# Moving the last batch's scatter, tile search and tables from the routers' blocks into the experts' blocks

### Which function is being tuned?

```python
x = x + attention(_layernorm(x), ...)      # 16 heads, causal
x = x + ffn(_layernorm(x), router_w, w1, w3, w2)
x = x + mamba(_layernorm(x), ...)          # 16 states, 512 steps
x = x + ffn(_layernorm(x), router_w, w1, w3, w2)

def ffn(x, router_w, w1, w3, w2):          # E = 8 experts, F = 512, K = 2
    top_vals, top_idx = jax.lax.top_k(x @ router_w, K)
    importance = softmax(top_vals)
    combine = sum_k(where(top_idx == e, importance, 0))
    gate = silu(einsum('th,ehf->etf', x, w1))
    up = einsum('th,ehf->etf', x, w3)
    expert_out = einsum('etf,efh->eth', gate * up, w2)
    return einsum('te,eth->th', combine, expert_out)
```

### Which lines change?

The last batch's scatter, the pad writes, the final tile search and its tables are issued in the experts' block. A first table is made earlier, from the rows of two batches (first mixture) or four (second), and serves the first 8 and the first 5 tiles of the experts' blocks. The first mixture's levels get one more at their head: the tiles that two batches fill completely, rounded down, as the second mixture already had. GpSimd waits for scatter, pads and second table before it loads the first tile that the first table doesn't serve.

```diff
+LEVELS = (1,) + DONE_AT
+HEAD_OF_ONE, HEAD_OF_TWO = 8, 5
 # attention block
-            way.finish_sp(sp)
             sp.wait_ge(kept, 16 * B)
...
             schedule(pool, norm, project, values, maxima, attend)
-            way.scatter(pool, B - 1, (B - 1) % 2)
...
+                if b == B - 1:
+                    way.find_tiles(dve, 1)
                 group(b, NH // 4 - 1)
+                if b == B - 1:
+                    way.read_tables(dve, O)
...
             way.find_pads(dve)
-            way.find_tiles(dve, len(DONE_AT))
-            way.read_tables(dve, misc[0])
...
                 turn_heads(b, NH // 4 - 1, more)
+                if b == B - 1:
+                    way.widen_tables(pe, O, 1)
...
-            way.widen_tables(pe, misc[0], 1)
 # Router
+    def scatter_last(self, pool, par):
+        self._tick(0)
+        for c in range(2):
+            for i in range(QT):
+                pool.indirect_dma_start(out=self.xs, out_offset=bass.IndirectOffsetOnAxis(ap=self.slot_now[par][:, c, i:i + 1], axis=0),
+                                        in_=self.xh[par][:, i, :], in_offset=None).then_inc(self.scattered, 16)
+
+    def last_landed(self, pool):
+        pool.wait_ge(self.scattered, 16 * 2 * QT * B)
+        pool.wait_ge(self.pads_in, 16 * E)
+        pool.wait_ge(self.tables_ready, 2)
+
     def finish_sp(self, sp):
...
-        sp.wait_ge(self.pads_in, 16 * E)
 # build_experts
                 for w, w_dram in zip(weights, weights_in):
                     sp.dma_start(w[:, e], w_dram[(e + loaded_first) % E].rearrange("(c p) f -> p c f", p=P)).then_inc(w_in, 16)
+                if e == 0:
+                    way.finish_sp(sp)
...
+            way.scatter_last(pool, (B - 1) % 2)
             for n in range(LB):
+                if n == head - LB:
+                    way.last_landed(pool)
                 turn_over(n, n, 0, 0 if n else None)
+            if head == 2 * LB:
+                way.last_landed(pool)
...
+            way.find_tiles(dve, levels, kept=False)
             gated(0, 0)
+            way.read_tables(dve, out_p[1], loaded_first, first + head)
...
                 pe.wait_ge(hT_ready, t + 1)
+                if isinstance(t, int) and t == 1:
+                    pe.wait_ge(way.tables_ready, 2)
...
             turn_x(1, 1, 1, 0)
+            way.widen_tables(pe, out_p[1], 2)
 # Mamba block
-            way2.finish_sp(sp)
...
-            way2.scatter(pool, B - 1, (B - 1) % 2)
...
                             way2.read_tables(dve, tile_u)
+                            way2.rotate_tables(dve, LOADED_FIRST, AHEAD_OF_TWO, AHEAD_OF_TWO + HEAD_OF_TWO)
...
             way2.find_pads(dve)
-            dve.wait_ge(t_known, INSIDE)
-            dve.wait_ge(t_out, INSIDE)
-            way2.find_tiles(dve, len(FULL_AT))
-            way2.read_tables(dve, pp, LOADED_FIRST)
...
-            way2.widen_tables(pe, pp, 2)
```

More of the change, by code:

```diff
@@ L194, in build_attention @@
         NW = 5
-        way.begin(sems, ctx, x, B, [misc[1], misc[0]], misc[0], attnT, level_at=DONE_AT)
+        way.begin(sems, ctx, x, B, [misc[1], misc[0]], misc[0], attnT, level_at=LEVELS)
         def schedule(eng, norm, project, values, maxima, attend):
@@ L791, in __init__ @@
         self.pads = sb("pads", [P, E], I32)
-        self.router_in, self.step_end, self.pads_ready, self.pads_in = (
+        NL = len(LEVELS)
+        self.xh = first.xh if first else [sb(f"xh{i}", [P, QT, HX]) for i in range(2)]
+        self.slot_now = first.slot_now if first else [sb(f"slot_now{i}", [P, 2, QT], I32) for i in range(2)]
+        self.tick = first.tick if first else sb("tick", [P, 2])
+        self.levels = first.levels if first else sb("levels", [P, NL, E])
+        self.tiles_to = first.tiles_to if first else sb("tiles_to", [P, 1 + NL, E])
+        self.cell = first.cell if first else {name: sb(f"cell_{name}", [P, NL, E])
+                                              for name in ("count", "ends", "starts", "off", "own")}
+        self.found = first.found if first else {name: sb(f"found_{name}", [P, 1]) for name in ("off", "expert", "none", "row", "shift")}
+        self.wide = self.tcmp[:, MTILES - 2 * MTILES // E:, :].rearrange("p a b -> p (a b)").rearrange("p (k t) -> p k t", k=2)
+        self.router_in, self.step_end, self.pads_ready, self.pads_in, self.cells_ready, self.tables_wide, self.tables_ready = (
             keep_sems.enter_context(nc.semaphore(f"{tag}_{name}"))
-            for name in ("router_in", "step_end", "pads_ready", "pads_in"))
+            for name in ("router_in", "step_end", "pads_ready", "pads_in", "cells_ready", "tables_wide", "tables_ready"))
+        self.plans, self.ends_done = 0, 1
         self.nc, self.eps, self.xs = nc, eps, xs
@@ L807, in rows_of, with begin @@
         return QT * (r % self.depth)
-    def begin(self, sems, ctx, x, depth, turn_banks, logit_bank, xT=None, level_at=(), full_first=False, count_bank=None):
+    def begin(self, sems, ctx, x, depth, turn_banks, logit_bank, xT=None, level_at=(), by_expert=False, count_bank=None):
         nc = self.nc
@@ L822, in begin @@
         self.count_bank = logit_bank if count_bank is None else count_bank
-        self.x, self.depth, self.level_at, self.full_first = x, depth, level_at, full_first
-        self.plans, self.ends_done = 0, 1
-        NL = len(level_at)
+        self.x, self.depth, self.level_at = x, depth, level_at
         self.stats_ = sb("stats", [P, QT, 6])
@@ L832, in begin @@
         self.shift = sb("shift", [P, QT])
-        self.xh = [sb(f"xh{i}", [P, QT, HX]) for i in range(2)]
         self.gap = sb("gap", [P, QT])
@@ L838, in begin @@
         self.lg = sb("lg", [P, QT, E])
-        self.lgT = sb("lgT", [E, S]) if full_first else None
+        self.lgT = sb("lgT", [E, S]) if by_expert else None
         self.top = [sb(f"top{c}", [P, QT]) for c in range(2)]
@@ L848, in begin @@
         self.slotf = sb("slotf", [P, 2, QT])
[L849 to L856, removed]
         self.stat_done = sem("stat_done")
@@ L878, in begin @@
         self.level_kept = sem("level_kept")
-        self.cells_ready = sem("cells_ready")
-        self.tables_wide = sem("tables_wide")
-        self.tables_ready = sem("tables_ready")
     def start_dve(self, dve):
@@ L965, in place @@
                                      self.free[:, :].rearrange("p (e a) -> p e a", a=1).to_broadcast([P, E, QT]), ALU.add))
-        if r in self.level_at:
-            nc.vector.tensor_copy(self.levels[:, self.level_at.index(r), :], self.run[:, :, QT - 1]).then_inc(self.level_kept, 1)
+        for i, at in enumerate(self.level_at):
+            if at == r:
+                nc.vector.tensor_copy(self.levels[:, i, :], self.run[:, :, QT - 1]).then_inc(self.level_kept, 1)
         then(nc.vector.tensor_copy(self.free[:, :], self.run[:, :, QT - 1]))
@@ L1010, in _then_end, with rotate_tables, then @@
         dve.wait_ge(self.step_end, self.ends_done)
+    def rotate_tables(self, dve, loaded_first, first, upto):
+        nc = self.nc
+        def then(ins):
+            self._then_end(dve, ins)
+        now = slice(first, upto)
+        then(nc.vector.tensor_scalar(self.tsum[:, now], self.tile_expert_f[:, now], float(loaded_first - E), -float(E), ALU.is_ge, ALU.mult))
+        then(nc.vector.tensor_tensor(self.tsum[:, now], self.tsum[:, now], self.tile_expert_f[:, now], ALU.add))
+        then(nc.vector.tensor_scalar(self.tile_expert[:, now], self.tsum[:, now], float(2 * E - loaded_first), None, ALU.add))
     def find_pads(self, dve):
@@ L1015, in find_pads, with find_tiles @@
         nc.vector.tensor_copy(self.pads[:, :], self.padf[:, :]).then_inc(self.pads_ready, 1)
-    def find_tiles(self, dve, NL):
+    def find_tiles(self, dve, NL, kept=True):
         nc = self.nc
@@ L1035, in find_tiles @@
         count, ends, starts, off, open_, own = (self.cell[name][:, 0:NL, :]
-                                                for name in ("count", "ends", "starts", "off", "open", "own"))
-        dve.wait_ge(self.level_kept, NL)
+                                                for name in ("count", "ends", "starts", "off", "count", "own"))
+        if kept:
+            dve.wait_ge(self.level_kept, NL)
         upto, before = self.tiles_to[:, 1:1 + NL, :], self.tiles_to[:, 0:NL, :]
@@ L1041, in find_tiles @@
         half = (P - 1) / (2.0 * P)
[L1042 to L1047, removed]
+        then(nc.vector.tensor_scalar(self.tiles_to[:, 1, :], self.tiles_to[:, 1, :], 1.0 / P, -half, ALU.mult, ALU.add))
+        if NL > 1:
+            then(nc.vector.tensor_scalar(self.tiles_to[:, 2:1 + NL, :], self.tiles_to[:, 2:1 + NL, :], 1.0 / P, half, ALU.mult, ALU.add))
         then(nc.vector.tensor_scalar(upto, upto, MAGIC, MAGIC, ALU.add, ALU.subtract))
@@ L1073, in find_tiles, with read_tables @@
                                 ALU.mult).then_inc(self.cells_ready, 1)
-    def read_tables(self, dve, bank, loaded_first=0):
+    def read_tables(self, dve, bank, loaded_first=0, first=0):
```

(30 more changed lines are left out.)

### Where does the old version spend its time?

One profiled execution on the slowest core, in us unless ns is written; L12 is line 12 of the kernel. 1 busy time (PEld: TensorE's weight loads), 2 busy tenths in 40 slices (PEclk: granted clock), 3 DMA queues, 4 the chain that ended last, 5 costly groups with the idle time before them and its releaser, 6 DMA issues. The chain is left out here.

```text
span 2302.4 us, 28630 instructions
## 1 busy us (share of the span) xinstructions
PE 1933.5 (84%) x8422; PEld 1069.7 (46%) x8423; DVE 1286.7 (56%) x2371; ACT 1035.9 (45%) x1829; POOL 737.6 (32%) x949
## 2 busy tenths in 40 slices
PE   2778878878888849957999898989798986599998
PEld 1334444445444426634455454444344543366665
DVE  4644654555545222211787888888897896222222
ACT  1134434334343412236677575867485763122222
POOL 0000110120101124424364554646343643344443
PEclk9689989989899969988999999999899998799999
DMA  4804053150440046355555555554245552642221
GB/s 145 164 2 93 20 112 67 46 112 31 81 93 30 29 161 173 46 151 167 152 150 158 149 163 149 157 155 128 87 148 151 157 164 67 207 119 42 46 44 22
DMA packets 173546, 249.62 MB, mean 108 GB/s; under 512 B 17872, under 2 KB 120592, under 8 KB 170256
## 3 DMA queue, kind: packets, MB, share of 16 engines
q1 hardware_dynamic: 142896, 203.64, 31.2%
q0 software_dynamic: 30528, 44.49, 9.9%
HBM read 188.21 MB, written 61.55 MB: 108 GB/s over the span
## 5 line engine op out<-in xcount | busy, mean ns | idle before, releaser
L2023 DVE TENSOR_TENSOR_SCAN ma_hs<-ma_dA,ma_dBx 128x1024 f32<-128x1024 f32 x128 | 310.1, 2423 | 0.0
L464 DVE TENSOR_REDUCE rowmax<-mx 128x1 f32<-128x384 f32 (+3 forms) x352 | 211.9, 638 | 149.6 <-PE mx L613 146.0
L392 ACT ACTIVATE probs<-sc 128x384 f32<-128x384 f32 (+1 forms) x384 | 184.1, 528 | 247.2 <-PE sc L644 245.4
L2188 PE MATMUL ma_yp<-ma_hC,cf 128*128 128x512 f32 x512 | 244.1, 599 | 0.0
L1344 DVE TENSOR_TENSOR f_hid<-f_gate,f_up_p 128x512 f32<-128x512 f32 x76 | 52.3, 688 | 302.1 <-PE f_up_p L1394 302.1
L2033 DVE TENSOR_TENSOR ma_hC<-ma_hs,ma_bC 128x1024 f32<-128x1024 f32 x128 | 155.8, 1217 | 87.6 <-issue 86.3
L611 PE MATMUL mx<-KS,QS 96*128 96x384 bf16 (+3 forms) x512 | 147.8, 335 | 66.4 <-DVE rowmax L464 58.5
L656 PE MATMUL O<-probs,V 128*32 128x512 f32 (+3 forms) x1024 | 161.8, 460 | 12.1 <-ACT probs L392 12.1
L1949 ACT ACTIVATE ma_dA<-ma_dt,ma_A 128x511 f32<-128x511 f32 x256 | 170.3, 715 | 0.3
L1185 POOL DMA_INDIRECT expert_rows_f<-f_xh,f_slot_now x128 | 141.3, 1104 | 44.3 <-issue 44.3
L2016 DVE TENSOR_TENSOR ma_dBx<-ma_dtx,ma_bB 128x1024 f32<-128x1024 f32 x128 | 153.9, 1203 | 1.5 <-PE ma_bB L2170 1.5
(11 more groups left out here) (276 smaller groups left out, 3527.5 us busy)
## 6 DMA issues: line engine op xcount, KB each, us to landing
ma_tw<-in_w_dram SPq DMA_DIRECT2D x204, 512.0 KB, 3.8
f_w<-in_w_dram SPq DMA_DIRECT2D x48, 512.0 KB, 5.1
qk_parts<-parts SPq DMA_DIRECT2D x8, 1536.0 KB, 6.1
f_xin<-expert_rows_f POOLq DMA_DIRECT2D x76, 132.5 KB, 2.4
ma_txin<-expert_rows_f SPq DMA_DIRECT2D x68, 132.5 KB, 3.9
QS<-qk_parts SPq DMA_DIRECT2D x16, 384.0 KB, 8.5
KS<-qk_parts SPq DMA_DIRECT2D x16, 384.0 KB, 10.3
QS<-qk_parts SPq DMA_DIRECT2D x16, 256.0 KB, 10.9
```

Of the source, the lines that this page charges most:

```text
L392: nc.scalar.activation(probs[h % 4][:, c0:c1], sc[n][:, 0:c1 - c0], ACT.Exp, scale=HD ** -0.5).then_inc(exp_done, 1)
L464: nc.vector.tensor_reduce(rowmax[:, i, h:h + n], mx[u % 2][:, 0:n * (i + 1) * P].rearrange("p (h k) -> p h k", h=n), AX.X, ALU.max).then_i ...
L2023: nc.vector.tensor_tensor_scan(hs[n % 2][:, :, :].rearrange(flat), dA[n % AHEAD][:, :, :].rearrange(flat), dBx[n % 2][:, :, :].rearrange(f ...
L2188: last = nc.tensor.matmul(yp[:, c, :], ident, hC[n % 2][:, c, :], start=n == 0, stop=n == NS - 1)
```

### What were the times without the change?

| what | value |
|---|---|
| median of 3 runs | 2305.38 us (2303.01 to 2308.86) |
| the profiled execution | 2304.35 us, span 2302.4 us |
| TensorE busy | 1933.5 us (84%) |
| VectorE busy | 1286.7 us (56%) |
| ScalarE busy | 1035.9 us (45%) |
| GpSimd busy | 737.6 us (32%) |
| mean granted TensorE clock | 0.931 |
| first gate matmuls of two tiles in the last block | 1997.62 and 2003.44 us, 5.82 us apart |

### What happened to the run time?

The edit saved 1.1% of the run time.

The changed kernel takes 2282.24 us (median of 4, 2281.59 to 2282.55) beside 2307.12 us for the kernel before in the same runs: a ratio of 0.9893, with a 95% interval of 0.9876 to 0.9910, so 24.9 us less (20.8 to 28.6). The kernel before varies more than the changed one (2303.01 to 2309.93 us here); in later runs its medians were 2304.69 and 2304.89 us, beside which the gain would be about 22.5 us. The profiled execution's span fell from 2302.4 to 2280.0 us. TensorE's busy time is the same (1935.0 us); what went is idle time at the two seams between blocks.

The account below looks back on a forecast made before the run. The prediction took the router's tail at both seams to be on the path, with TensorE setting the pace right behind. Saving 25.5 us, less 1.5 for moved work and 4 for weight waits, gives 20 us: 2285 us, range 2277 to 2297.

Parts of the forecast that it names:

- the scatter with its landing lay on the path: At both seams, ending blocks at the pads instead of GpSimd's closing tick saves 12.75 and 12.78 us, 25.5 us together.
- the start-up of a block (5.8 and 4.3 us) stays: At the two seams, the gap before the next part's weight loads was taken as start-up the change leaves: 5.8, 4.3 us.
- 1 us in the second part: In the second experts' part, TensorE's estimated waiting for weights delayed by pad writes and scatter traffic: 1 us.
- a later expert 3 to 5 us behind: In the experts' parts, pads issued after the first expert's weights make each later expert's weights come 3 to 5 us later.
- some 7: SyncE's weight loads were put at some 7 us an expert, from fifteen loads for five experts in 29.76 us.
- 3 us of waiting for weights in the first part: In the first experts' part, TensorE's estimated waiting for later weights, with full tiles first: 3 us.
- 1.5 us for the moved operations: Charge of 1.5 us for the moved work, the early search and three operations added to the Mamba stage.
- the slower outcome: TensorE waits about 3 us on each of eight first-part weight loads, adds queue behind scatters: near 2313 us; slower: 0.04.

### Why was the prediction right, and where its sum was not?

**The main cause.** The kernel gains 24.9 us (2282.24 us, ratio 0.9893) because the two blocks ahead of the experts' parts no longer end with GpSimd's scatter and the pad writes, nor with GpSimd's drain behind them (the instruction that an engine runs at the end of a block, before the next block may start). Between the moment when VectorE has the places of the pads ready and the next block's first weight load the kernel before spent 18.50 and 17.05 us, the changed one 0.29 and 0.28 us. With the scatter alone put back in the old blocks the kernel took 2309.08 us, and the gain was gone; with the pad writes alone put back it took 2294.26 us, 12.0 us more than the changed kernel.

**Right: the scatter with its landing lay on the path.** From the pads to the end of GpSimd's last instruction behind its scatter the forecast took 12.75 and 12.78 us, 25.5 us together, and both are gone.

**Wrong: "the start-up of a block (5.8 and 4.3 us) stays".** This was the gap from GpSimd's last instruction to the next block's first weight load. It was no start-up. It was GpSimd's drain at the block's end, 5.29 and 3.84 us long in the trace of before, plus the block's signals. VectorE comes last now and drains in 0.21 us. The seams gave 18.2 and 16.8 us, so 35.0 - 25.5 = 9.5 us that the forecast left out. With GpSimd made to wait for the pads and then do nothing, drains of 4.64 and 3.19 us came back on the path, the first weight loads followed the pads by 5.16 and 3.69 us, and the kernel took 2288.40 us, 6.2 us more than the changed one.

**Mis-sized: "1 us in the second part" for weights that come late.** The forecast let the last block lose 1 us because the pads are issued between the first and the second expert's weights. It lost 8.7 us: 6.4 us up to the second tile's gate, most of it a wait of 6.3 us for weights, and some 2.3 us because TensorE, after that pause, took 3.77 us for gate matmuls and 2.37 us for up matmuls that took 1.98 and 1.88 us before. The granted clock was 0.50, the level of 1.2 GHz, in the block's first 12 us and 0.78 in the next 12; before it was 0.50 and then 0.95. The forecast put a later expert 3 to 5 us behind, without a working, and added up issue times (its rows, 29.76 us for five experts, make 6.0 us an expert and not "some 7"). Counted from the first weight load, the second expert's weights had landed after 22.5 us, in the kernel before after 15.0 us: of these 7.5 us only 2.3 are later issue. What cost more was traffic. The loads took 8.5 to 11.1 us to land where they took 4.1 to 5.9 us, with the DMA engines 86 and 87% busy in the block's first two stretches of 12 us instead of 69 and 64%. The Trainium skill says on its page "DMA: Bandwidth & Descriptors", under "Issuing engines are not separate DMA queues", that DMAs from SyncE and GpSimd end up on the same 16 DMA engines and interleave; the trace agrees, as SyncE's weights landed later beside its own pads and GpSimd's scatter. With the pads issued after the second expert's weights the kernel took 2274.03 us, 8.2 us less, and the second tile waited for no weights. With the scatter moved later instead the loads landed in 5.0 to 6.7 us and that wait fell to 0.63 us, so both streams together made it.

**About right, for another reason: "3 us of waiting for weights in the first part".** That part gave back 3.0 us, but TensorE hardly waited for weights there: from the second tile to the tenth every tile followed as before, though the second expert's weights landed late here too (21.3 us behind the first weight load, before 14.4 us, but still ahead of the third tile's gate at 22.8 us). The loss has three pieces. Up to the first tile's gated product it is 0.8 us. At the eleventh tile it is 1.4 us: the gated product comes 7.19 us behind the one before instead of 5.82 us, and TensorE waits for a tile of token rows that GpSimd loads, as GpSimd's adds to the output wait up to 4.8 us each for the add before them to land (up to 4.4 us in the kernel before). With the scatter or the pads back in the old blocks this piece was absent; why the adds landed later was not tried. Behind the last tile it is 0.8 us, of which 0.65 is GpSimd's drain, 4.64 us at the end of this block instead of 3.98. That the estimate came out is luck.

**Charged too much: 1.5 us for the moved operations.** The early search in the attention cost nothing: this execution was 0.99 us behind at 692 us, ahead of all that changed, and 1.00 us behind when the pads were ready. The Mamba stage lost 0.3 us.

**Not met: the slower outcome.** It wanted TensorE to wait about 3 us on each of eight weight loads in the first part. Behind the first tile no tile there lost time to weights.

So two errors of 9.5 and 7.7 us, with opposite signs, nearly cancelled: 35.0 us at the seams, less 3.0 us in the first part, 0.3 us in the Mamba stage and 8.7 us in the last block. That is 23.0 us, beside a forecast of 20 us; that the sum came so close is luck, as two of its terms were not what they were taken for. This execution's late start of 1 us and small waits of the kernel before in the last block, which the changed one lacks, leave the 22.4 us by which the spans differ. The medians differ by 24.9 us, and by 22.5 us where the kernel before is taken at the 2304.7 us of its later runs.

### What carries over to other kernels?

At a boundary that all engines must reach, look at who comes last and at the drain behind it: here it paid to let VectorE come last, with a drain of 0.21 us, and to send GpSimd there early; made to come last with nothing to do, GpSimd cost 6.2 us. What is left to look at in this kernel are the ends of the two experts' blocks, where GpSimd still comes last and drains for 4.64 and 5.78 us. Work moved from such a boundary into the next stage shares the DMA engines with that stage's first loads, so issue what is needed soonest first: here eight pad writes moved behind one more expert's weights were worth 8.2 us between the medians and 6.1 us between the spans of the profiled executions, a quarter to a third of the whole gain. Moving work further without counting the issuing engine's own deadlines backfires: the scatter issued one tile later freed the weights and cost 12.0 us, since GpSimd's row loads came late, in the last block one by 19.7 us behind the one before it.

### What did the runs show of the hardware that was not expected?

GpSimd's drain at the end of the attention's block took 4637 ns when its last work lay just behind it and also when it had been idle for some 40 us. At the end of the Mamba stage's block it was 3186 ns in both cases, there with some 14 us idle in the second. With one more scatter of eight indirect DMAs in the block it was 5291 and 3839 ns, about 0.65 us more each time, and the first experts' block paid the same 0.65 us when that scatter came to it (3983 to 4637 ns). In the last block one more scatter added only 0.16 us (5612 to 5775 ns). So the length followed what GpSimd had issued in the block and not when it was done, but it is not a fixed price for each scatter; why, no run here shows. VectorE's drain in the same places took 0.21 us, and 0.80 us in the kernel before, where the table search stood ahead of it; SyncE's took 7 ns.
